# Reordered fill, later weight splits and a reordered ending in a fused attention and gated-FFN kernel

### What is the reference?

```python
# x: (4, 512, 512); 16 heads of 32; hidden width of the FFN 1408
xn = layernorm(x)
q, k, v = split(xn @ w_qkv)                    # per head
q, k = rope(rmsnorm(q) * q_gamma), rope(rmsnorm(k) * k_gamma)
s = softmax(causal(q @ k.T / sqrt(32))) @ v @ w_out
W(wq, sc) = (float(wq) - 128) * sc[:, None]    # int32 weights
h = silu(xn @ W(wq_gate, s_gate).T) * (xn @ W(wq_up, s_up).T)
g = silu(h @ W(wq_down, s_down).T)
out = x + s * g
```

### What was edited?

The order of the work in the fill is another on TensorE, ScalarE, VectorE and GpSimd. The high part of w_out (`split_w(G)`) moves from ScalarE's fill to beat 0, and GpSimd's eight low parts of the late weights are made in beats 0 to 5 (two a beat at first) instead of one in each of beats 0 to 7. GpSimd's `norm` stands ahead of the layer norm's `rstd_block` in its beat, TensorE's first third of the output projection of a batch's first block stands behind two P V parts, and some low parts of raw chunks come a beat later. In the ending, two scalings stand ahead of the reciprocal and of low parts 7 and 8, and the loads of raw chunks 9 to 11 stand between the reciprocal's store and its load back.

```diff
@@ -228,14 +228,15 @@
                 beat(0, c)
 
         LAST = B * G - 1
-        LATE_W = [(g, k) for g in (G - 1, G) for k in range(KT)]
+        LATE_W = {0: ((G - 1, 0), (G - 1, 1)), 1: ((G - 1, 2), (G - 1, 3)), 2: ((G, 0),), 3: ((G, 1),), 4: ((G, 2),),
+                  5: ((G, 3),)}
         LOAD_WD = {45 + m: m for m in range(MT)}
         LOAD_HF = {53: (0,), 54: (1,), 55: (2,), 57: (3,), 58: (4,), 59: (5,),
-                   61: (6,), 62: (7,), 63: (8,), 64: (9, 10, 11)}
-        SPLIT_HF = {54: (0,), 55: (1,), 56: (2,), 59: (3,), 60: (4,), 61: (5,), 64: (6, 7)}
+                   61: (6,), 62: (7,), 63: (8,)}
+        SPLIT_HF = {54: (0,), 55: (1,), 56: (2,), 59: (3,), 60: (4,), 61: (5,), 63: (6,)}
         DOWN_AT = {57: ((0, 0, 4),), 58: ((0, 4, 8),), 59: ((0, 8, MT), (1, 0, 3)), 60: ((1, 3, 8),),
                    61: ((1, 8, MT), (2, 0, 4)), 62: ((2, 4, 8),), 63: ((2, 8, MT),)}
-        LATE_SPLIT = {0: (8,), 1: (9,), 2: (10,), 3: (11,)}
+        LATE_SPLIT = {2: (9, 10), 3: (11,)}
         for b in range(2, B):
             LATE_SPLIT.update({4 * (b - 1) + t: tuple(2 * NC * b + v for v in part)
                                for t, part in ((1, (0, 1, 2)), (2, (3, 4)), (3, (5,)))})
@@ -518,9 +519,10 @@
             for a in range(2):
                 sp.wait_ge(s_out[a], 16 * (2 * (B - 1) + 1))
             den_in(LAST)
-            load_xs(0, 0)
+            for v in range(9, 12):
+                load_hf(v)
             den_back(LAST)
-            for t in range(1, TB):
+            for t in range(TB):
                 load_xs(0, t)
             for n in range(B * TB):
                 b, t = divmod(n, TB)
@@ -639,44 +641,46 @@
                     rope(j + 6, (c + 6) % 2, (c + 6) % 4)
                 if there(j, NB):
                     keep_past(j, 1)
+                if k == 3 and there(4 * r + (c - 7) // 4, B * G) and c != NB - 1:
+                    norm(4 * r + (c - 7) // 4)
                 b, t = ln_at(r, c)
                 if t is not None:
                     rstd_block(b, t)
                 if k == 1 and there(4 * r + (c - 5) // 4, B * G):
                     out_sum(4 * r + (c - 5) // 4)
-                if k == 3 and there(4 * r + (c - 7) // 4, B * G) and c != NB - 1:
-                    norm(4 * r + (c - 7) // 4)
                 if there(j, NB):
                     keep_past(j, 2)
                 if c == NB - 1:
                     norm(LAST - 1)
-                if c < len(LATE_W):
-                    w_low(*LATE_W[c])
+                for g, k in LATE_W.get(c, ()):
+                    w_low(g, k)
 
             def fill():
                 first_rstd(0)
                 first_rstd(1)
-                first_rstd(2)
                 pool.wait_ge(id_in, 16)
                 pool.tensor_copy(idr[:], idf[:]).then_inc(idr_ok, 1)
+                first_rstd(2)
                 tables()
-                w_low(1, 2, 2)
                 first_rstd(3)
                 inv_rms(0, 0)
+                gate_scales()
                 rope(0, 0, 0)
                 inv_rms(1, 1)
-                gate_scales()
+                w_low(1, 2, 2)
                 rope(1, 1, 1)
                 inv_rms(2, 0)
                 inv_rms(3, 1)
                 rope(2, 0, 2)
+                rope(3, 1, 3)
                 inv_rms(4, 0)
-                rope(3, 1, 3)
                 rope(4, 0, 0)
                 inv_rms(5, 1)
+                w_low(2, 0)
                 rope(5, 1, 1)
-                for k in range(KT):
-                    w_low(2, k)
+                w_low(2, 1)
+                w_low(2, 2)
+                w_low(2, 3)
 
             fill()
             run_beats(pool, beat)
@@ -823,10 +827,6 @@
 
                     act.wait_ge(w_lo, 2)
                     act.wait_ge(w_lp, 1)
-                if c == 8:
-
-                    act.wait_ge(w_lp, 5 + len(LATE_W))
-
                 d_s, t_s = at(c, 20)
                 s_on = t_s is not None and there(r + d_s, B)
 
@@ -853,6 +853,9 @@
                     m_evac(4 * r + c // 4, c // 4 % 2)
                 if attend:
                     exps(j, c, 1)
+                if c == 8:
+
+                    act.wait_ge(w_lp, 5 + 2 * KT)
                 if k == 0 and (c - 8) // 4 % 4 != G - 1 and there(4 * r + (c - 8) // 4, B * G):
                     o_high(4 * r + (c - 8) // 4, (c - 8) // 4 % 4)
                 o_out()
@@ -873,6 +876,8 @@
                     o_high(4 * r + (c - 7) // 4, G - 1)
                 gu_weights(half_at(c + 1, 0))
                 gu_weights(half_at(c + 1, 1))
+                if c == 0:
+                    split_w(G)
                 for v in SPLIT_HF.get(c, ()):
                     high(v)
 
@@ -889,56 +894,59 @@
                 square(n, n % 2, n // 4, n % 4)
 
             def fill():
+                xt_high(0, 0)
                 split_w(0)
-                xt_high(0, 0)
                 xt_high(0, 1)
+                first_square(0)
+                xt_high(0, 2)
                 split_w(1)
                 gu_weights(0)
+                xt_high(0, 3)
+                first_square(1)
                 gu_weights(1)
-                first_square(0)
-                xt_high(0, 2)
-                first_square(1)
-                xt_high(0, 3)
+                t_high(0, 0)
+                gu_weights(2)
                 first_square(2)
-                t_high(0, 0)
+                turned(0)
                 first_square(3)
-                turned(0)
+                split_w(2)
                 t_high(1, 1)
+                gate(0)
+                first_square(4)
                 turned_k(0)
-                first_square(4)
                 turned(1)
                 t_high(2, 0)
                 turned_k(1)
-                gate(0)
+                t_high(3, 1)
                 turned(2)
-                t_high(3, 1)
+                first_square(5)
                 turned_k(2)
-                first_square(5)
-                gu_weights(2)
+                gu_weights(3)
                 turned(3)
-                gu_weights(3)
-                split_w(2)
+                gu_weights(4)
                 turned_k(3)
                 t_high(4, 0)
                 split_w(3)
+                turned(4)
                 gate(2)
-                turned(4)
+                turned_k(4)
                 first_square(6)
-                turned_k(4)
-                split_w(G)
-                gu_weights(4)
                 gu_weights(5)
 
             fill()
             run_beats(act, beat)
 
-            for n in range(B * TB):
+            outer(0, 0)
+            high(7)
+            high(8)
+            outer(0, 1)
+            for n in range(2, B * TB):
                 b, t = divmod(n, TB)
                 for v in LATE_SPLIT.get(n, ()):
                     high(v)
+                if n == 3:
+                    o_high(LAST, G - 1)
                 outer(b, t)
-                if n == 2:
-                    o_high(LAST, G - 1)
                 if TB < n <= 2 * TB:
                     s_evac(B - 1, n - TB - 1, LATE_PS[n - TB - 1])
             outer(B - 1, TB - 1, 1)
@@ -1103,6 +1111,8 @@
                     p_low(j, 0)
                 if rms and k != 3:
                     unit_rms(j + 6, (c + 6) % 2)
+                for v in SPLIT_HF.get(c - 1, ()) if c <= 57 else ():
+                    low(v)
                 for b, t in xt_at(c)[1:]:
                     xt_low(b, t)
                 if mxs:
@@ -1131,7 +1141,7 @@
                     ln_apply(b, t)
                 if c - 1 in LOAD_WD:
                     wd_weights(LOAD_WD[c - 1])
-                for v in SPLIT_HF.get(c, ()):
+                for v in SPLIT_HF.get(c, ()) if c > 56 else ():
                     low(v)
 
             def first_v(n):
@@ -1139,62 +1149,63 @@
 
             def fill():
                 ln_stats(0, 0)
+                ln_apply(0, 0)
                 ln_stats(0, 1)
-                ln_apply(0, 0)
                 ln_apply(0, 1)
+                xt_low(0, 0)
                 ln_stats(0, 2)
-                xt_low(0, 0)
-                ln_apply(0, 2)
                 w_low(0, KT)
                 xt_low(0, 1)
+                ln_apply(0, 2)
                 ln_stats(0, 3)
                 squares(0, 0)
-                xt_low(0, 2)
                 ln_apply(0, 3)
                 first_v(0)
+                xt_low(0, 2)
                 unit_rms(0, 0)
+                xt_low(0, 3)
                 squares(1, 1)
-                xt_low(0, 3)
                 first_v(1)
                 rope_sum(0, 0)
+                t_low(0, 0)
                 unit_rms(1, 1)
+                w_low(1, 2)
+                first_v(2)
                 squares(2, 0)
-                t_low(0, 0)
-                first_v(2)
+                first_v(3)
                 squares(3, 1)
                 rope_sum(1, 1)
-                w_low(1, 2)
                 unit_rms(2, 0)
 ...
             fill()
             run_beats(dve, beat)
```

(103 more changed lines are left out.)

### Where does the old version spend its time?

One profiled execution on the slowest core, in us unless ns is written; L12 is line 12 of the kernel. 1 busy time (PEld: TensorE's weight loads), 2 busy tenths in 40 slices (PEclk: granted clock), 3 DMA queues, 4 the chain that ended last, 5 costly groups with the idle time before them and its releaser, 6 DMA issues.

```text
span 709.2 us, 12522 instructions
## 1 busy us (share of the span) xinstructions
PE 657.7 (93%) x3670; PEld 555.8 (78%) x3670; DVE 540.8 (76%) x1344; ACT 456.5 (64%) x1010; POOL 409.6 (58%) x590
## 2 busy tenths in 40 slices
PE   4889998889999999899999999999999989978997
PEld 4768887778888888788888878887878867756886
DVE  4666778898788779997877799869786787466574
ACT  3476776687676667876765668766657576643431
POOL 5965677767565657876666668757665573510000
PEclk9999999999999999999999999999999989999999
DMA  7326544314434222244442232243443614379873
GB/s 278 157 91 201 162 160 148 122 60 136 120 106 120 82 99 76 61 136 120 106 121 74 90 89 59 73 129 112 134 137 94 180 43 119 109 229 338 273 276 105
DMA packets 62531, 94.40 MB, mean 133 GB/s; under 512 B 12032, under 2 KB 24320, under 8 KB 62336
## 3 DMA queue, kind: packets, MB, share of 16 engines
q1 hardware_dynamic: 62464, 93.59, 42.7%
HBM read 59.09 MB, written 25.82 MB: 120 GB/s over the span
## 4 chain that ended last, share of the span: by engine, by line
PE 56%; POOL 13%; issue 8%; DVE 7%; DMA 4%; ACT 3%; SPq 1%; POOLq 0%; DVEq 0%; ACTq 0%
PE bank L1386 16%; PE bank L1283 11%; PE bank L1323 6%; PE bank L1362 5%; PE bank L1412 5%; PE bank L1411 5%; POOL rr L597 4%; PE bank L1344 3%; POOL pp L617 3%; PE bank L1308 3%; PE bank L1295 3%; DMA wd_raw<-w_down 2%; POOL rb L606 2%; POOL ra L603 2%; DVE bank L1040 1%
## 5 line engine op out<-in xcount | busy, mean ns | idle before, releaser
L617 POOL TENSOR_SCALAR_AFFINE_SELECT pp<-pp 128x256 fp32r<-128x256 f32 x256 | 109.0, 438 | 150.1 <-DVE pp L1018 149.8
L1040 DVE CUSTOM_DVE_ANT_0 bank<-bank,msk_w 128x128 f32<-128x128 f32 (+3 forms) x256 | 121.2, 509 | 44.1 <-PE bank L1344 43.8
L1018 DVE TENSOR_TENSOR pp<-pf,pp 128x512 fp32r<-128x512 f32 (+1 forms) x192 | 131.9, 687 | 8.3 <-ACT pp L744 8.1
L597 POOL TENSOR_TENSOR rr<-ss,half 128x8 f32<-128x8 f32 x64 | 108.0, 1688 | 28.8 <-DVE ss L986 28.5
L1283 PE MATMUL bank<-wq,xnt_h 128*128 128x384 f32 x512 | 112.9, 343 | 11.1 <-DVE qn L998 6.8
L743 ACT ACTIVATE pf<-bank 128x512 f32<-128x512 f32 (+1 forms) x192 | 100.6, 524 | 32.6 <-PE bank L1308 24.1
L1386 PE MATMUL bank<-xnt_h,wgu 128*128 128x512 f32 x352 | 100.4, 407 | 9.9 <-DVE g L1068 7.5
L1323 PE MATMUL bank<-pp,va 128*65 128x512 f32 (+3 forms) x512 | 98.7, 311 | 3.6 <-POOL pp L617 3.4
L1283 PEld LDWEIGHTS bank<-wq,xnt_h 128*128 128x128 f32 x512 | 89.6, 190 | 14.9 <-issue 8.2
L744 ACT ACTIVATE pp<-bank 128x512 fp32r<-128x512 f32 (+1 forms) x192 | 101.1, 526 | 0.0
L1386 PE MATMUL bank<-xnt_l,wgu 128*128 128x512 f32 x352 | 97.1, 398 | 0.0
(11 more groups left out here) (80 smaller groups left out, 1181.3 us busy)
## 6 DMA issues: line engine op xcount, KB each, us to landing
wgu<-wg_dram SPq DMA_DIRECT2D x66, 256.0 KB, 3.1
hf_dram<-g SPq DMA_DIRECT2D x44, 256.0 KB, 3.3
hf_raw<-hf_dram SPq DMA_DIRECT2D x16, 512.0 KB, 6.9
wg_dram<-wgu SPq DMA_DIRECT2D x22, 256.0 KB, 3.1
xr<-x SPq DMA_DIRECT2D x16, 256.0 KB, 4.2
oh<-oraw SPq DMA_DIRECT2D x64, 64.0 KB, 2.0
ol<-oraw SPq DMA_DIRECT2D x64, 64.0 KB, 2.0
rdb<-rd_dram SPq DMA_DIRECT2D x16, 256.0 KB
```

The lines of the kernel that those rows point to most:

```text
L597: pool.tensor_tensor(rr[:, s, :], ss[:, s, :], half[:], ALU.pow).then_inc(rr_ok, 1)
L617: op = pool.affine_select(pp[:, :, a:a + P], pp[:, :, a:a + P], [[0, 2], [1, P]], ALU.is_ge, 0.0, base=0, channel_multiplier=-1)
L1018: dve.tensor_tensor(pl[:, tile], pf[:, tile], ph[:, tile].bitcast(F32), ALU.subtract).then_inc(pl_ok, 1)
L1040: op = dve.tensor_tensor_reduce(bank[:, a * w:(a + 1) * w], bank[:, a * w:(a + 1) * w], msk_w[:, N - w:N], 1.0, -3.0e38, ALU.add, ALU.max, ...
```

### What were the times without the change?

| | |
|---|---|
| median of 3 runs | 710.67 us (707.9 to 711.34) |
| profiled execution, its own time | 710.96 us |
| span in the profile, mean granted TensorE clock | 709.2 us, 0.985 |
| busy: TensorE matmul, weight load | 657.7 us (93%), 555.8 us (78%) |
| busy: VectorE, ScalarE, GpSimd | 540.8, 456.5, 409.6 us |
| DMA | 94.40 MB, mean 133 GB/s |

### What was expected?

After the fill TensorE was taken to set the time, its matmuls unchanged, so only its idle time could shrink. Terms 3 + 2 + 0.5 + 0.7 = 6.2 us take 710.7 to 704.5 us, range 701.0 to 709.0.

### Did it help?

New time over old: 0.9838, so faster.

| | before | after |
|---|---|---|
| median | 709.5 us (4 runs, 707.9 to 711.34) | 699.24 us (4 runs, 698.49 to 701.39) |
| ratio | | 0.9838, 95% interval 0.9804 to 0.9873 |
| span of the profiled execution | 709.2 us | 699.7 us |
| TensorE busy in it | 657.7 us | 654.5 us |

What follows compares the result with a forecast made beforehand.

Steps and rivals of the forecast that it cites:

- The ending: End of kernel: two scalings go ahead, about 2 us of TensorE's 5.2 us wait come back; 3 us gained counted.
- Moving the split of w_out: Border of fill and beats: TensorE's 2.6 us wait on a VectorE gating shrinks with the split in beat 0; 2 us gained.
- The rest of the fill: Fill: the first projection's 3.1 us wait goes partly; 0.5 us gained, an estimate.
- The wait for mrow: Beats: the output projection's first part waits less for mrow; at most 1.9 us, counted as 0.7 us.
- Late weight splits and norm ahead of the rstd: Beats: two weight splits a beat in beats 0 and 1, and norm moved ahead, cost nothing visible; no term in the sum.
- The feared loss by later loads: Ending: later loads of raw chunks 9 to 11 and xs stretch its chain by 2 to 3 us; chance of slower 0.07.
- The feared hold-up of exponentials and selects: First beats: moved split and two low parts delay ScalarE and GpSimd by 2 to 3 us; chance of slower 0.07.
- the 713 it names: Whole kernel: time in us if hold-up and later loads both come in full; otherwise 710; chance of slower 0.07.

### Why the time fell by more than the prediction said

The main cause is that orders in the fill and the beats, which the prediction passed over or sized too small, gave the whole gain, and the ending, its largest term, gave none. With only GpSimd's norm moved ahead of the rstd and the output projection's first part moved behind two P V parts the kernel took 704.95 us, 0.9% less than before; with only the late weight splits spread over beats 0 to 5, 707.64 us, 0.4% less; with only the new fill 707.29 us, 0.7% less; and with everything but the new ending 699.06 us, against 699.24 us for the whole change. The three single gains add up to 14 us by their ratios where everything but the ending gave 12.5, which their intervals allow (each reaches 2 to 3 us to either side). Laid side by side, the two traces show 4.5 us from the fill, 2.4 from the splits and norm in beat 7, 3.8 from norm's and the first part's new places, 1.2 around beat 56, and 1.7 lost in the ending.

**The ending, forecast 3 us gained: wrong, none, and by the traces a loss.** The prediction saw that TensorE's 5.2 us wait for the first scaling would end early, and it did (1.9 us are left for the scaling and 1.5 us for low part 7). The step that failed is that time saved there reaches the end. Two tiles later TensorE needs the high part of the last unit's normalised output. Counted from ScalarE's first exponential of beat 62, TensorE was ready for it after 27.5 us instead of 30.3, so 2.8 us of the forecast 3 were there; but the high part began after 32.2 us instead of 29.3, and TensorE waited 5.4 us for it, which it had not done before. The reason seen in the trace is the chain for that output. The reciprocal itself came 1.1 us later. The norm starts 11.9 us after the reciprocal in both orders: before, the loads of three raw chunks stand ahead of the reciprocals' store, and the load back was issued 5.3 us after the store; now they stand between the two, the load back was issued 2.0 us after the store and norm started 9.6 us behind it instead of 6.3. And then ScalarE's high part stands behind a SiLU that waited 7.3 us for VectorE's first finish, which waited 4.6 us for xs: 1.9 us more. With the raw chunks' loads put behind the load back, the norm started 4.4 us sooner and TensorE no sooner, for the first of the chunks then came 5.9 us later. With the old ending put back in the changed kernel, from beat 62 to the end took 100.7 us, with the new ending 102.0; in all, six profiles with the old order took 98.5 to 100.7, and the two with the new one (in one of them the loads swapped) 102.0 and 102.1. Whether the high part placed ahead of that SiLU would help was not tried.

**Moving the split of w_out, forecast 2 us: right in mechanism and size, small in effect alone.** Moved alone, it shortened the time from the start of TensorE's fourth gate half (one half of the gate and up product) to that of its fifth from 5.68 to 3.87 us, so by 1.8 us. By beat 6 0.4 us were gone again, and the time alone was 709.82 us (ratio 0.9985, interval 0.9954 to 1.0016).

**The rest of the fill, forecast 0.5 us: too small.** Fill and beats 0 to 5 together gave 4.5 us where 2.5 were forecast. The prediction counted waits and not what goes with them, the clock. To the start of beat 6, before and after (span, then TensorE's busy us and matmuls; the third number from the end is the mean granted clock):

```profile
0.00:108.78 108.78, 92.04 (x501) 78.72 (x502) 73.04 (x211) 70.58 (x152) 72.80 (x106) 0.97 0.50 171
```

```profile
0.00:104.28 104.28, 89.24 (x501) 76.26 (x502) 74.55 (x211) 70.41 (x151) 76.54 (x108) 1.00 0.52 178
```

For the same 501 matmuls TensorE is busy 2.8 us less and idle 1.7 us less. The busy part goes with the granted clock: 0.84 between 30 and 40 us and 0.83 between 50 and 60 in before, 1.00 all the way after. From 54.2 to 56.0 us it was 0.50 in before and 1.00 after, and a gate matmul took 397 ns as a rule and 628 to 767 ns in the half-clock stretches of before. By the Trainium skill, "TensorE: Matmul & The Clock Gate", Part 1, the clock gate passes all pulses (2.4 GHz) or, when cold, half of them (1.2 GHz). That agrees with the two levels seen here. With the new fill the clock held from 20 to 60 us in all four profiles that have it; with the new fill alone it fell between 60 and 70 us instead, and 2 us of lead went. The wait of 3.1 us for xnt_l, from which the 0.5 us were taken, is gone whole.

**The wait for mrow, forecast 0.7 us: right in mechanism, a third of the size.** The trace of before has three waits of 0.65 us each, 1.9 us, and the prediction discounted them with no reason from the trace. All three went: beats 20, 36 and 52 became 0.7 us shorter each, 2.1 us.

**Late weight splits and norm ahead of the rstd, forecast to change nothing: wrong, 2.6 to 4.1 us.** In before the last low part of w_out ended in GpSimd's beat 7, behind a norm, and ScalarE waited 2.35 us for it at the head of beat 8. The whole core followed: the beat took 12.16 us and takes 9.75. With the splits alone spread that wait was gone; with norm alone moved it was 1.5 instead of 2.3 us. The 2.4 us are the size at full clock. In the three other profiles with spread splits beat 7 took 11.2 to 11.3 us, part of it at half clock, and 0.9 us were left. The norm's new place gave 0.9 us more in each of beats 24 and 40, since it fills the 2.2 us in which GpSimd idled for VectorE's variance and no longer holds up a select that TensorE waited 1.1 us for. The prediction looked at what GpSimd's moved work costs and not at who waits for it.

**Low parts of raw chunks a beat later, not in the forecast: 1.3 us.** Beats 55 and 56 took 19.05 us in before and 17.77 after. They took 17.75 and 17.76 us in the two other profiles with these low parts a beat later and 19.04 to 19.07 in all five with the old place, at full clock in all eight, so the gain is theirs by elimination. In before VectorE waited 1.4 and 1.1 us, at the ends of beats 54 and 55, for ScalarE to make the high part first; in the changed kernel both waits are gone, and TensorE's longest wait for VectorE in the two beats is 0.6 instead of 1.5 us.

**The feared loss by later loads: in part there.** It is the ending's, 1.2 us against the old order in the changed kernel. The feared hold-up of exponentials and selects is small: a 1.7 us wait of TensorE for a gated product in beat 1. With both in full the prediction's own terms give 710.5 us (704.5 and twice 3), not the 713 it names.

The steps of the two traces add up: 4.5 to beat 6, 2.4 in beat 7, 2.1 and 1.7 in the five beats named, 1.2 in beats 55 to 57, less 0.7 in beat 51 and 1.7 in the ending, 9.5 of the 9.6 us between the spans. The 0.7 us of beat 51 is no effect of the change: its lists are the same, and it took 10.46 us in before and 10.67 to 11.40 in seven further profiles.

### What carries over to other kernels?

An engine with 40% idle time can still stand at the head of the chain in single beats: ask of each operation moved which wait ends behind it, and lay two traces side by side at a landmark of each beat, which shows steps of 0.7 us that the totals, with several microseconds between executions, hide. Taking away the wait in front of a chain of loads gives nothing if the next operand comes through the same loads; follow the chain to the next thing that the engine needs before counting the gain. Count a wait that goes at full size in the sum, and add that TensorE may keep its full clock where it used to fall. And before a step between two traces is given to the change, look at the same beat in other executions.

### What did the runs show of the hardware?

TensorE's clock fell after short waits in dense work, and not in each execution, and the length of the wait alone doesn't tell when. Of the fourteen waits of 1.69 to 2.56 us in beats 1 to 8 of the eight profiles, seven were followed by a half-clock stretch (1.69, 1.76, 1.91, 1.94, 2.10, 2.54 and 2.54 us) and seven weren't (five of 1.69 or 1.70, one of 1.94 and one of 2.56 us). With the same lists in beat 7 the changed kernel waited 1.45 us and kept 1.00, and with the old ending put back it waited 1.91 us and ran part of the beat at half clock, which cost 1.5 us. At the border of fill and beats it was regular: the three profiles with the 2.6 us wait there have 0.83 between 50 and 60 us, the five without it 1.00. Such falls may be a good part of the spread between executions of one kernel, which was not counted out.

The load of the reciprocals over four heads is slow for its 256 KB: in the changed kernel it was issued at 601.24 and norm, which waited for it, started at 607.62, 6.4 us later. In the eight profiles the last two such loads took 5.8 to 6.6 us to norm's start, and 9.6 us the one that had three raw chunks issued just ahead of it; loads of x of the same size landed 4.2 us after their issue (median, in the kernel before).

```profile
601.24 0.60 SPq L404 DMA_DIRECT2D rdb<-rd_dram  x1
...
607.62 1.29 POOL L632 TENSOR_TENSOR on<-on,rdb 128x512 f32<-128x512 f32 x1 [1.57 <-DMA rdb<-rd_dram]
```

By the Trainium skill, "DMA: Bandwidth & Descriptors", Rules for kernel authors, an outermost dimension below 16 confines a DMA to at most that many engines, and here it is 4. The longer time agrees with it; how many engines it used was not looked at.
